# Two transformer layers with conditioning: first two steps written out, the second layer's conditioning in six pieces, weight conversions moved

**Profiler page.** How to read it: one execution, slowest core, us unless ns; L and a number is a source line. 1 busy time by engine, 2 the same in 40 slices (tenths; PEclk the granted TensorE clock), 3 DMA queues, 4 the chain that set the end, 5 groups by cost and what they waited for, 6 DMA issues and landing times.

```text
span 781.4 us, 14628 instructions
## 1 busy us (share of the span) xinstructions
PE 675.8 (86%) x5592; PEld 573.8 (73%) x5592; DVE 435.1 (56%) x854; ACT 408.4 (52%) x703; POOL 288.6 (37%) x299
## 2 busy tenths in 40 slices
PE   3569696999999998789987897898999989899977
PEld 3538374889898988688865876777787877778777
DVE  3334344555657563766763757757585866555230
ACT  1212255556566655635555466665656656656622
POOL 4110204143434342615253345644425252424333
PEclk9957576799999999979998998999999999999979
DMA  7339364444444446413232244130313222230100
GB/s 195 73 80 247 86 153 90 94 85 113 88 108 81 107 97 159 78 39 87 74 83 77 64 135 131 45 106 14 101 44 89 66 83 55 56 83 9 39 23 15
DMA packets 110248, 67.45 MB, mean 86 GB/s; under 512 B 41242, under 2 KB 108042, under 8 KB 110180
## 3 DMA queue, kind: packets, MB, share of 16 engines
q1 hardware_dynamic: 107700, 64.94, 33.8%
q10 hardware_dynamic: 2480, 1.59, 0.9%
HBM read 30.27 MB, written 7.11 MB: 48 GB/s over the span
## 4 chain that ended last, share of the span: by engine, by line
PE 47%; DVE 15%; SPq 11%; ACT 9%; POOL 8%; issue 6%; DMA 2%; ACTq 1%; POOLq 0%; DVEq 0%
PE ps L1174 10%; PE ps L1394 9%; SPq L341 6%; SPq L325 4%; PE ps L1376 4%; PE ps L1352 3%; PE ps L1218 3%; PE ps L1116 3%; DVE mx L927 3%; PE ps L1322 3%; POOL qk_row L475 2%; DVE rs L913 2%; PE ps L1289 2%; PE ps L1135 2%; PE ps L1125 2%
## 5 line engine op out<-in xcount | busy, mean ns | idle before, releaser
L467 POOL TENSOR_TENSOR g_lo<-g_y,g_hi 128x768 fp32r<-128x768 f32 x48 | 87.7, 1839 | 184.8 <-ACT g_hi L659 184.8
L1376 PE MATMUL ps<-hs,w 128*128 128x256 f32 (+1 forms) x1008 | 137.8, 293 | 7.9 <-ACT g_y L654 5.4
L1376 PEld LDWEIGHTS ps<-hs,w 128*128 128x128 f32 (+1 forms) x1008 | 128.7, 196 | 14.0 <-ACT g_y L654 8.5
L635 ACT ACTIVATE prob<-ps 128x1024 f32<-128x1024 f32 x96 | 98.5, 1026 | 72.5 <-PE ps L1314 39.9
L1394 PE MATMUL ps<-w,g_hi 128*128 128x288 f32 x576 | 126.8, 305 | 0.1
L1394 PEld LDWEIGHTS ps<-w,g_hi 128*128 128x128 f32 x576 | 94.9, 191 | 4.7 <-POOL g_lo L467 0.3
L654 ACT ACTIVATE g_y<-ps 128x256 f32<-128x256 f32 x144 | 54.7, 383 | 67.3 <-PE ps L1376 59.4
L1394 PE MATMUL ps<-w,g_lo 128*128 128x288 f32 x288 | 89.2, 310 | 0.0
L927 DVE TENSOR_REDUCE mx<-ps 128x4 f32<-128x1024 f32 x64 | 75.0, 1217 | 6.2 <-PE ps L1289 6.2
L1174 PE MATMUL ps<-wqkv,hs 128*128 128x288 f32 (+1 forms) x448 | 74.2, 318 | 2.3 <-POOL wqkv L483 2.3
L1174 PEld LDWEIGHTS ps<-wqkv,hs 128*128 128x128 f32 (+1 forms) x448 | 66.0, 203 | 6.1 <-issue 3.0
(11 more groups left out here) (133 smaller groups left out, 1189.5 us busy)
## 6 DMA issues: line engine op xcount, KB each, us to landing
stack<-qk_h SPq DMA_DIRECT2D x128, 126.0 KB
stack<-qk_l SPq DMA_DIRECT2D x64, 126.0 KB
w_raw<-in_w SPq DMA_DIRECT2D x6, 576.0 KB, 6.1
w_raw<-in_w SPq DMA_DIRECT2D x6, 432.0 KB, 5.9
xp<-in_x SPq DMA_DIRECT2D x16, 144.0 KB, 3.3
ada_w<-in_ada_w SPq DMA_DIRECT2D x8, 288.0 KB
stack<-qk_h SPq DMA_DIRECT2D x128, 18.0 KB
v_scratch<-qk_row SPq DMA_DIRECT2D x16, 144.0 KB, 2.8
```

Source lines behind the costliest of these rows:

```text
L467: pool.tensor_tensor(g_lo[:, 3 * j:3 * j + 3, :], g_y[:, (u + j) % 2, :, :], g_hi[:, 3 * j:3 * j + 3, :].bitcast(F32), ALU.subtract).then_ ...
L635: act.activation(prob[:, at:at + 2, :], ps[:, S0:S1 + 1, :], ACT.Exp).then_inc(exp_done, 1)
L1376: ins = pe.matmul(ps[:, (W0, W1)[m % 2], 0:TOK], w1[0:rows, b, m * P:(m + 1) * P], hs[0:rows, 1, a, :], start=(n == 0), stop=(n == len(PAS ...
```

**Starting point.**

| what | value |
|---|---|
| time, median of 3 (lowest to highest) | 786.18 us (785.69 to 787.48) |
| the profiled execution: its time / its span | 783.66 us / 781.4 us |
| granted TensorE clock, mean of the span | 0.919 |
| TensorE busy | 675.8 us (86%) |
| VectorE / ScalarE / GpSimd busy | 435.1 / 408.4 / 288.6 us |
| share of the chain that ended last: TensorE, VectorE, sync queue, ScalarE | 47%, 15%, 11%, 9% |

**Reference program.**

```python
ada = silu(c) @ ada_w + ada_b                     # (8, 6*288): computed once per layer
shift_a, scale_a, gate_a, shift_m, scale_m, gate_m = split(ada, 6)
x = x + gate_a * attention(layernorm(x) * (1 + scale_a) + shift_a, qkv, proj)
x = x + gate_m * mlp(layernorm(x) * (1 + scale_m) + shift_m, fc1, gelu, fc2)
# second layer: the same with rmsnorm, normalized q and k, and tanh on both gates
```

**Change tried.** Steps -2 and -1 are gone as steps: their work for units 0 and 1 is written out, in its own order on each engine, ahead of a loop that starts at step 0. x of unit 0 is the first load, and the old x of unit 0 is loaded before step 0. Unit 0's k-side stack transfers (six) and layer 0's fc1 weights are issued by ScalarE's queue. Layer 1's conditioning, its weights and its products, is cut into six pieces, one in each of steps 0 to 5. The conversions of proj, fc1 and fc2 weights stand in other places, with the fc1 conversion in four parts between other work in steps 1 and 9, and the proj conversion of layer 1 inside the MLP of step 8. "unit 0's maxima in two pairs" are the four `max_scores(0, k)`. The core of the diff:

```diff
 # sync queue
+            def load_piece(k):
+                wait(sp, ada_ps, 4 + k if k > 0 else 0)
+                at = k * ADA_KIND if k < 4 else 4 * ADA_KIND + (k - 4) * D
+                sp.dma_start(ada_piece[:, 0:2, :], A["ada_w1"][:, 0:2, at:at + D]).then_inc(piece_in, 16)
...
             def step(n):
...
-                if n == -2:
-                    load_wproj(0)
                 if is_unit(S):
+                    if S == NB:
+                        sp.wait_ge(gates_out, 32)
                     load_gate_a(S)
...
+                if 0 <= n < 6:
+                    load_piece(n)
+                if n == 6:
+                    store_gates(1)
                 if is_unit(R) and layer_of(R) == 0:
                     stack_rows(R, 0)
                     stack_rows(R, 1)
                     stack_tail(R)
-                if is_unit(S):
+                if n == 0:
+                    load_w2(0)
+                if is_unit(S) and S > 0:
                     load_xr(S)
...
-                if n == -2:
-                    load_ada(1, 0)
-                    load_ada(1, 1)
-                    load_w1(0)
-                    store_gates(0)
-                if n == -1:
-                    sp.wait_ge(ada_ps, 6)
-                    load_w2(0)
-                    store_gates(1)
-                    sp.wait_ge(gates_out, 32)
-            for n in range(-2, NU + 2):
...
+            stack_rows(0, 0)
+            stack_tail(0)
+            load_xp(2)
+            v_to_groups(0)
+            stack_rows(1, 0)
+            stack_rows(1, 1)
+            stack_tail(1)
+            load_xr(0)
+            load_wproj(0)
+            v_to_groups(1)
+            store_gates(0)
+            sp.wait_ge(gates_out, 16)
+            for n in range(0, NU + 2):
                 step(n)
 # ScalarE
+            def stack_rows_k(u):
+                act.wait_ge(qkh_done, 3 * u + 2)
+                act.wait_ge(qkl_done, 3 * u + 2)
+                for half in range(2):
+                    for part, tile in enumerate((qk_h, qk_l, qk_h)):
...
+                        act.dma_start(to.rearrange("d (h a t) -> d h a t", h=7, a=2).bitcast(F32),
+                                      src.bitcast(F32)).then_inc(stacked(u)[0], 16)
...
+            def w1_high(c):
+                act.activation(w1[:, c, :], w1_raw[:, 3 + c, :], ACT.Copy).then_inc(w1_hi, 1)
...
+                if O in (0, 8):
+                    act.wait_ge(w1_in, 16 * W_DMAS * (layer_of(O) + 1))
+                    rest_high(w1_raw, 0, QKW, (3, 8)[layer_of(O)])
                 chunk(5)
...
+                if O in (0, 8):
+                    w1_high(0)
                 chunk(6)
...
+                if O in (0, 8):
+                    rest_high(w1_raw, QKW, F, (4, 9)[layer_of(O)])
                 chunk(7)
...
+                if O in (0, 8):
+                    w1_high(1)
...
-                if O == 7:
-                    act.wait_ge(ss_done, 2 * (R - NB))
-                    blocks_high(wproj_raw, wproj, 1, wp_in, WP_DMAS, wp_hi, 7, D)
-                if O == 8:
-                    act.wait_ge(ss_done, 2 * (R - NB))
-                    act.wait_ge(w1_in, 16 * W_DMAS * 2)
-                    for c in range(2):
-                        rest_high(w1_raw, QKW * c, QKW * c + QKW, 8 + c)
-                        act.activation(w1[:, c, :], w1_raw[:, 3 + c, :], ACT.Copy).then_inc(w1_hi, 1)
...
                         gelu(O, m)
...
+                        if O == 7 and m == 5:
+                            act.wait_ge(ss_done, 2 * (R - NB) + 2)
+                            blocks_high(wproj_raw, wproj, 1, wp_in, WP_DMAS, wp_hi, 7, D)
...
+                    if n == 1 and i == 4:
+                        w2_high(0)
...
+                    if n == 0 and i == turn:
+                        act.wait_ge(b2_chain, 2)
+                        blocks_high(wproj_raw, wproj, 0, wp_in, WP_DMAS, wp_hi, 2, D)
...
+            modulate(0, 0)
+            rest_high(wqkv_raw, QKW, 3 * D, 1)
+            for part in range(3):
+                qk_high(0, part)
+            modulate(1, 0)
+            stack_rows_k(0)
+            for t in range(NT):
+                values_out(0, t)
+            load_w1(0)
+            order_q(0, 0)
+            order_q(0, 1)
+            qk_high(1, 0)
+            qk_high(1, 1)
...
+            negate_max(0)
+            max_rows(0)
+            qk_high(1, 2)
 # GpSimd
+                if n == 1:
+                    for c in range(3):
+                        w2_low(0, c)
...
-                if n == -1:
-                    blocks_low(w1_raw, w1, 0, w1_hi, w1_lo)
-                if n == 0:
-                    for c in range(3):
-                        w2_low(0, c)
 # VectorE, at the end of a step
+                if 0 <= n < 6:
+                    piece_out(n)
 # TensorE
+            def condition_piece(k, u):
+                pe.wait_ge(piece_in, 48 * (k + 1))
+                pe.wait_ge(mx_done, n_chunks(u + 1))
+                if k < 4:
+                    ins = kind_product(lambda m, blk: ps[0:m, M1, blk * NB:(blk + 1) * NB], ada_piece, 0)
+                else:
+                    ins = gate_product(ps[0:NB, M1, 0:D], ada_piece, 0)
+                ins.then_inc(ada_ps, 1)
...
-                if n == -2:
-                    condition(0, 1)
-                if n == -1:
-                    condition(1, 0)
-                    condition(1, 1)
+                    if 0 <= n < 6 and i == min(turn + 2, pieces - 1):
+                        condition_piece(n, X)
...
-            condition(0, 0)
-            for n in range(-2, NU + 2):
+            condition(0)
+            transpose_z(0, 0)
+            for i in range(5):
+                qk_block(0, i)
+            transpose_z(1, 0)
+            pe.wait_ge(wr_done, 2)
+            for t in range(NT):
+                values(0, t)
+            for i in range(4):
+                qk_block(1, i)
+            condition(1)
+            for k in range(4):
+                max_scores(0, k)
+            pe.wait_ge(mod_set, 2)
+            for t in range(NT):
+                values(1, t)
+            transpose_max(0)
+            qk_block(1, 4)
+            condition_gate(0)
+            for n in range(0, NU + 2):
                 step(n)
```

More of the change, by code:

```diff
@@ L142, in build @@
         mx = sb("mx", [P, NT * H])
+        ada_piece = sb("ada_piece", [P, 3, D])
         nm = sb("nm", [2 * H, TOK], F32R)
@@ L185, in build @@
         set_up, b2_chain, fill_in, zero_in = sem("set_up"), sem("b2_chain"), sem("fill_in"), [sem("zero_in0"), sem("zero_in1")]
-        ada_in = [[sem(f"ada_in{l}{p}") for p in range(2)] for l in range(2)]
+        ada_in, piece_in = [sem("ada_in0"), sem("ada_in1")], sem("piece_in")
         ada_ps, mod_set, rows_set, tanh_done, gates_out = (
@@ L225, in _, with load_ada @@
         def _(sp):
-            def load_ada(layer, part):
-                to, w, b, done = ada_w[layer], A[f"ada_w{layer}"], A[f"ada_b{layer}"], ada_in[layer][part]
+            def load_ada(part):
+                to, w, b, done = ada_w0, A["ada_w0"], A["ada_b0"], ada_in[part]
                 kinds = slice(2 * part, 2 * part + 2)
@@ L301, in store_gates @@
                 wait(sp, tanh_done, layer)
-                sp.dma_start(gates_dram[layer].rearrange("b g d -> b (g d)"), ada_rows[layer]).then_inc(gates_out, 16)
+                sp.dma_start(gates_dram[layer], ada_rows[layer]).then_inc(gates_out, 16)
             def stack_rows(u, side):
@@ L330, in stack_tail @@
                 sp.wait_ge(qkl_done, 3 * u + 3)
-                for side in range(2):
+                for side in sides:
                     for half in range(2):
@@ L362, in v_to_groups @@
                              v_dram[par].rearrange("(j g) (h d) -> h j g d", j=8, h=H)).then_inc(v_in[par], 16)
[L364 to L379, removed]
             def step(n):
@@ L415, in step @@
                     load_w1(1)
-                if n == -2:
-                    load_ada(1, 0)
-                    load_ada(1, 1)
-                    load_w1(0)
-                    store_gates(0)
-                if n == -1:
-                    sp.wait_ge(ada_ps, 6)
-                    load_w2(0)
-                    store_gates(1)
-                    sp.wait_ge(gates_out, 32)
-            for n in range(-2, NU + 2):
+            for half in range(NT):
+                sp.dma_start(xp[:, half, :], A["x"][0, P * half:P * half + P, :].rearrange("(j r) d -> r j d", r=H)).then_inc(xp_in, 16)
+            sp.dma_start(c_t[:, :, :], A["c_t"]).then_inc(c_in, 16)
+            for tile, name in ((ident, "ident"), (mask_w, "mask_w"), (gains, "gains"), (apart, "apart")):
+                sp.dma_start(tile[...], A[name]).then_inc(const_in, 16)
+            load_ada(0)
+            load_wqkv(0)
+            load_ada(1)
+            load_xp(1)
+            for layer in range(2):
```

(192 more changed lines are left out.)

97 lines of the change are left out of this document (27 added, 70 removed).

**Outcome.** Run time went down by 3.0%.

| | before | after |
|---|---|---|
| time, median (lowest to highest) | 785.93 us (784.98 to 787.48) | 763.86 us (761.51 to 764.70) |
| ratio after / before | | 0.9696, 95% interval 0.9653 to 0.9738 |
| span of the profiled execution | 781.4 us | 762.5 us |
| granted TensorE clock, mean | 0.919 | 0.931 |
| TensorE busy | 675.8 us (86%) | 669.8 us (88%) |

A forecast was written before the change was run, and what follows sets the result against it. It saw a prologue chain that no engine fills, then first steps paced by the sync queue. Sum: 786 - 28 - 8 - 6 + 6 = 750 us, 8 times in 10 between 738 and 767.

The forecast's parts named there:

- Unit 0's scores wait until 96.22 in the kernel before.: Prologue: unit 0's scores wait until 96.22 while TensorE multiplies the second layer's conditioning for 17.6 us (70.55 to 88.1).
- Unit 0 stacked near 41, its scores from 52.: Prologue after the change: unit 0's data stacked near 41 us, its scores starting near 52; gain not kept whole.
- Unit 2's first stack issue at 81 instead of 109.5, minus 28 us.: Sync queue: after unit 1's 24 issues (20 us), projection weights, values and gates, unit 2's stack starts at 81; minus 28 us.
- Half of the 17.3 us between two stacks, minus 8.: Step 1, sync queue: old x loaded before step 0, so half of the 17.3 us from 129.14 to 146.44 goes.
- The change of layers, minus 6.: ScalarE at the change of layers: projection weight conversion moved behind the MLP ends an in-order wait, freeing about 6 us.
- The pieces and the conversions in step 1, plus 6.: Conditioning pieces, 1.2 to 1.5 us each where TensorE is full, and first-layer MLP weight conversions in step 1: plus 6 us.

**Why the prediction had the sign and the range, and was 14 us too fast.**

The forecast was 750 us (738 to 767), the measured time 763.86. **The main cause of the gain** has two parts. One is the shorter prologue, read from the two traces. The second layer's conditioning, 17.6 us of TensorE (70.55 to 88.1) ahead of unit 0's scores, and the work on its results on VectorE and ScalarE (88.15 to 93.83, with a weight conversion between) ahead of unit 0's first exp, left it; the first exp comes at 60.3 instead of 95.1 us, and after step 0 had given 15.9 us back, unit 1's comes at 102.7 instead of 121.6, 18.9 us earlier. No run put the conditioning back, so how much of this is its leaving and how much the new order of the rest was not separated. The other part is the order on ScalarE at the change of layers, 12.7 us in the traces, and this a run shows: with the second layer's conversions put back alone the kernel took 774.21 us, 10.4 more by the medians, and in its trace the 12.7 us were gone. Steps 1 to 6 gave 12.5 us of lead back between the two.

- *Unit 0's scores wait until 96.22 in the kernel before.* This line was misread: its first scores ran at 88.04, right behind the products, and those at 96.22 are the second group, which waited for the first exp (timeline of TensorE before).

```profile
88.04 1.12 PE L1314 MATMUL ps<-stack 63*128 63x128 f32 x8
96.22 1.11 PE L1314 MATMUL ps<-stack 63*128 63x128 f32 x8 [7.06 <-ACT prob L635]
```

- *Unit 0 stacked near 41, its scores from 52.* Missed by 7 to 8: ScalarE could go on at 47.78 and the first scores ran at 59.63. The MLP weights, loaded at the same time, held the stack transfers up; with that load moved later, ScalarE went on at 41.41. But that kernel took 762.56 us, no difference clear of the noise, so this miss cost little.
- *Unit 2's first stack issue at 81 instead of 109.5, minus 28 us.* **This is the step that failed**: it came at 93.49, minus 16. The sync queue started unit 1's stack only at 50.45, after unit 0's values had gone through memory (41.60 to 49.27), waited 3.7 us inside it for the low parts of q and k, issued its last transfer at 73.49, spent 7.1 us on the projection weights (74.80 to 81.86), 3.7 us on the values' way through memory (81.90 to 85.63) and 4.5 us on the gates (85.68 to 90.19), then x, gate and the first piece. How the 81 was added up is not given beyond the 20 us of unit 1's issues. Inside the list the queue waited 9.8 us for landings (5.8 for unit 0's values, 1.9 for unit 1's, 2.1 for the gates) besides the 3.7 for q and k, about as much as the 12.5 us missed. That the queue is the limit was right, and a run shows it: with the projection weights alone moved to ScalarE's queue, the stack began at 85.91 and the kernel took 753.43 us.
- *Half of the 17.3 us between two stacks, minus 8.* From the last issue of unit 2's stack, which ends at 113.4, to the first of unit 3's (127.60) it is 14.2 us, so minus 3. The wait for the old x is gone, and with it the queue's wait of 8.5 us for unit 3's q and k that stood behind it. But the list between the two stacks grew: the second MLP weights (1.4 us) and the second piece of the conditioning (1.3 us) are issued there, and the landing of the values, behind these weights, kept the queue waiting 4.6 us instead of 2.1 (timeline of the sync queue after the change).

```profile
113.43 1.41 SPq L272 DMA_DIRECT2D w_raw<-in_w  x3
114.95 1.23 SPq L365 DMA_DIRECT2D v_scratch<-qk_row  x2
120.91 0.58 SPq L368 DMA_DIRECT2D v_sb<-v_scratch  x1
121.53 3.55 SPq L284 DMA_DIRECT2D xp<-in_x  x2
...
127.60 1.80 SPq L332 DMA_DIRECT2D stack<-qk_h  x2
```

- *A wait that the prediction did not foresee.* The first piece of the second layer's conditioning stands in TensorE's order ahead of unit 1's scores, and its load at the end of the queue's list: TensorE waited 9.4 us for it. With all six pieces left out, unit 1's first exp came at 90.2 instead of 102.7, but the gap between the two stacks was still 13.2 us, and only about 4 us reached the end (759.59 us, an interval that overlaps that of the changed kernel).
- *The change of layers, minus 6.* The mechanism was right and the size half: 12.7 us. Step 8, where the projection weights are converted, gave 7.2 us, and step 9, with the split conversion of the MLP weights, 5.5, for which the sum had no term; the two were put back only together.
- *The pieces and the conversions in step 1, plus 6.* The lead falls by 6.0 us from unit 1 to unit 6, which agrees in size; the products, priced at 1.2 to 1.5 us each, take 3.53 us for the first one at a granted clock of 0.50, and 1.9 us (three) and 1.65 us (two) at 1.00. How much of the 6 us is theirs stays open.
- *Not in the sum*: step 6 loses another 6.5 us. The new wait for the second layer's gate rows is not the cause: with their store issued ahead of it, 4.7 us were lost and the time was 760.33 us, an interval that overlaps that of the changed kernel. In that step TensorE spent some 24 us at the lower clock level (granted 0.50, 1.2 GHz) instead of some 10, which fits the loss in size; what brings that about was not settled.

That the time still fell into the range is in part luck. With the measured sizes the sum is -16 - 3 - 12.7 + 6 + 6.5 = -19.2 us, near the 18.9 us between the two profiled executions: the gains at the start were priced 17 us too high and a loss of 6.5 us was left out, while the change of layers, priced 6.7 us too low, made up for part of it.

**What to carry to other kernels.**

When one queue carries many small transfers, write its list out with issue times and with the landings it waits for in between, and read off when the transfer that paces the next step comes: moving 15 issues (7 us) to a queue that stood idle gave 10 us here, while an earlier start of unit 0's scores, by 4 us, gave no difference clear of the noise. An item put at the end of that list had better not be awaited by an engine that executes in order and has the next step behind it: here TensorE stood 9.4 us for one. Conversions of weights that are not needed yet belong behind the work that others wait for, not ahead of it.

**What the runs showed of the hardware.**

- **Less work, slower steps.** With the second layer's conditioning left out, steps 2 and 3 took 41.3 and 40.4 us instead of 38.8 and 37.3: from 150 to 160 and from 190 to 200 us TensorE was busy 7.44 and 8.19 of 10 us and its granted clock was 0.66 (a mix of the full level of 2.4 GHz and the lower one of 1.2), against 10.00 busy and 1.00 with the products in. Whether the idling or the clock came first was not tested.
- **Two engines, one instruction, two times.** In step 6, VectorE's conversion of the 98x576 remainder of the qkv weights took 0.91 us when it began at 325.19, just ahead of GpSimd's subtraction (325.43), in the kernel before, and 2.57 us when it began at 315.27, just behind one (315.18), in the changed kernel. The Trainium skill, page "SBUF — State Buffer", section "SBUF: two separate sides", says that a VectorE instruction with two SBUF inputs and a GpSimd instruction that reads SBUF take a shared port pair for a whole instruction, and that whoever starts first blocks the other. The traces agree in which one was slow; no run here separated the two.
- **Bulk loads beside it delayed a landing.** Unit 0's stack was usable 7.5 us after its last issue had ended (40.24 to 47.78; 8.3 us after that issue began) with 1.7 MB of weights under way, at 309 GB/s in the stretch from 40 to 45 us; with the weights loaded later, 1.2 us after (40.22 to 41.41).
